# A four-layer forward pass on one core: the timetable of the engines' parts rewritten

## What was changed

Only the table changes. A slot in it may now have a decimal: parts of one engine in one slot are ordered by it (before, by the order in which the rows are written). The function `row` records it, and each slot is sorted at the end. Nearly all rows are written out with new slots; the parts themselves, their semaphores and the fixed work of a slot stay. `HELD` and the bank rule stay, so banks follow from the new order.

```diff
@@ -276,95 +276,99 @@
 
         PLAN = {eng: [[] for _ in range(SLOTS)] for eng in ("PE", "ACT", "DVE", "POOL", "SP")}
 
-        def row(piece, r, ahead, first=0, **slots):
+        def row(piece, r, ahead, **slots):
             for eng, where in slots.items():
                 for k, j in enumerate(where):
-                    PLAN[eng][j].append((piece, r, ahead, first + k))
-
-        for j0, r, ahead, outs, res in ((0, 1, -1, (8, 9, 10, 11), (10, 12)), (HALF, 0, 0, (74, 75, 77, 78), (76, 79))):
-            row("d_turn", r, ahead, PE=[j0 + 2, j0 + 4, j0 + 5, j0 + 6])
-            row("i_turn", 1 - r, 0, PE=[j0 + 3, j0 + 5, j0 + 6, j0 + 7], ACT=[j0 + 4, j0 + 6, j0 + 7, j0 + 8])
-            row("d_gate", r, ahead, DVE=[j0 + 3, j0 + 5, j0 + 6, j0 + 7])
-            row("d_out", r, ahead, PE=outs, DVE=res)
-
-        UNIT = [11 + 3 * gu for gu in range(NG * NU)]
+                    PLAN[eng][int(j)].append((j, piece, r, ahead, k))
+
+        row("d_turn", 1, -1, PE=[4, 4.2, 4.3, 6.1])
+        row("i_turn", 0, 0, PE=[4.1, 5, 6, 7], ACT=[4, 6, 7, 10])
+        row("d_gate", 1, -1, DVE=[5, 6, 6, 6])
+        row("d_out", 1, -1, PE=[7, 7, 8, 8], DVE=[7, 11])
+        row("a_score", None, 1,
+            PE=[11, 11, 12, 12, 14, 14, 15, 15, 17, 17.2, 18, 18, 20, 20, 21, 21, 23, 23, 24, 24, 26.1, 26.2, 27.1, 27.2, 29, 29, 30.1, 30.2, 32, 32, 33, 33.2, 35.1, 35.2, 36, 36, 38, 38, 39, 39, 41, 41, 42, 42.1, 44.1, 44.2, 45, 45],
+            ACT=[11, 12, 12, 13, 14, 15, 15, 16.1, 17, 18, 18, 19.1, 20, 21, 21, 22, 23, 24, 24, 25, 26, 27.2, 27.3, 28.1, 29, 30.1, 30.2, 31, 32.1, 33, 33, 34, 35, 36, 36, 37, 38, 39, 39, 40, 41.2, 42, 42, 43.2, 44, 45, 45, 46])
+        row("p_in", 1, 0, PE=[13, 16, 19.1, 22], ACT=[14, 16, 19, 22])
+        row("q_stat", None, -1, ACT=[20], DVE=[14, 19, 19])
+        row("a_mask", None, 1, POOL=[14, 15, 20, 24, 25, 29, 32, 35, 37, 41, 45, 46])
...
+        row("p_conv", 1, 0, DVE=[16, 16, 16, 17, 17, 17, 20, 20, 20, 23, 23, 23])
+        row("a_weigh", None, 1, PE=[17.1, 19, 22, 26, 27, 31.1, 35, 37, 40.1, 44, 46, 48])
...
+        row("p_dt", 1, 0, PE=[33.3, 37, 40, 42.2], ACT=[34, 37, 41.1, 43.1], DVE=[36, 38, 41, 44], POOL=[36, 39, 42, 44])
+        row("p_du", 1, 0, ACT=[41, 43, 46, 52.2])
...
+        row("z_in", 0, 0, PE=[47, 47, 49, 51], ACT=[48, 51, 52, 52.1])
         row("a_onturn", None, 1, PE=[53, 53], ACT=[54, 54])
...
+        row("a_wo", None, 1, PE=[55, 57], DVE=[56, 57])
...
         row("f_turn", None, 1, PE=[63, 63], ACT=[64, 64])
+        row("i_turn", 1, 0, PE=[64, 68.2, 69.1, 70.1], ACT=[67, 69.1, 70, 70])
+        row("d_turn", 0, 0, PE=[65, 68, 69, 70])
         row("f_rest", None, 1, DVE=[65, 65, 66, 66])
-        row("f_gate", None, 1, PE=[67, 67, 68, 68, 69, 70], ACT=[68, 68, 69, 69, 70, 71])
...
-        row("f_up", None, 1, PE=[71, 72, 73, 74, 75, 76], DVE=[73, 73, 74, 75, 76, 77])
-        row("f_down", None, 1, PE=[78, 80, 82, 84], DVE=[81, 86])
...
-        row("m_x", None, 1, POOL=[91])
-        row("m_turn", None, 1, PE=[94, 94], ACT=[95, 95])
-
-        row("q_stat", None, -1, DVE=[20, 22, 23], ACT=[26])
...
-        row("q_quant", None, -1, DVE=[66, 67, 67, 68, 69, 70], POOL=[71, 72, 73])
...
-        for i in range(NT):
-            j = 88 + 6 * i
-            row("q_gate", None, -1, first=2 * i, PE=[j, j + 1], ACT=[j + 1, j + 2])
...
-            row("q_up", None, -1, first=2 * i, PE=[j + 3, j + 4], DVE=[j + 4, j + 6])
-            row("q_hquant", None, -1, first=QHEAD * i, DVE=[j + 6, j + 6, j + 6, j + 7, j + 7, j + 8])
-            row("q_htail", None, -1, first=QTAIL * i, POOL=[j + 8, j + 9, j + 9])
-            row("q_hturn", None, -1, first=2 * i, PE=[j + 10, j + 10], ACT=[j + 11, j + 11])
-            row("q_down", None, -1, first=i, PE=[j + 12], DVE=[j + 13])
-
...
-        row("z_in", 0, 0, PE=[46, 47, 48, 50], ACT=[47, 48, 49, 51])
...
-        row("z_in", 1, 0, PE=[77, 79, 81, 83], ACT=[78, 80, 82, 84])
...
-
...
-        row("a_weigh", None, 1, PE=[j + 5 + (gu % NU == 0) for gu, j in enumerate(UNIT)])
-        row("a_score", None, 1, PE=[j + c for j in UNIT for c in (0, 0, 1, 1)], ACT=[j + c for j in UNIT for c in (0, 1, 1, 2)])
-        row("a_mask", None, 1, POOL=[j + 3 for j in UNIT])
-        row("a_sums", None, 1, ACT=[j + 6 for j in UNIT[NU - 1::NU]], PE=[j + 7 for j in UNIT[NU - 1::NU]], DVE=[j + 8 for j in UNIT[NU - 1::NU]])
-
-        for j0, j, r, ahead in ((13, 30, 1, 0), (97, 107, 0, 1)):
-            late = (0, 3, 6, 9) if r else (0, 2, 4, 6)
-            row("p_in", r, ahead, PE=[j0 + c for c in late], ACT=[j0 + c + 1 - r for c in late])
-            row("p_conv", r, ahead, DVE=[j0 + c + 2 - r for c in late for k in range(PAD)])
...
-            late = (4, 7, 10, 13) if r else (4, 5, 6, 7)
-            row("p_dt", r, ahead, PE=[j + c for c in late], ACT=[j + c + 1 - r for c in late], DVE=[j + c + 2 - r for c in late],
-                POOL=[j + c + 3 for c in late])
...
-
...
-        row("l_O", 0, 0, SP=[14])
...
+        row("f_gate", None, 1, PE=[67, 67, 68.1, 68.3, 69.2, 70.3], ACT=[68, 68, 69, 69.2, 70, 71])
+        row("d_gate", 0, 0, DVE=[67, 69, 69, 70.2])
...
+        row("q_quant", None, -1, DVE=[69, 70, 70.1, 71, 72.2, 73], POOL=[77, 80, 81])
+        row("f_up", None, 1, PE=[70.2, 71, 72.2, 73, 73, 75], DVE=[72, 72.1, 74.1, 74.2, 74.3, 76])
+        row("d_out", 0, 0, PE=[72, 72.1, 73, 74], DVE=[74, 75])
+        row("z_in", 1, 0, PE=[76, 77, 79, 82], ACT=[76, 79, 82, 82])
+        row("f_down", None, 1, PE=[80, 81, 83, 85], DVE=[81, 86])
+        row("m_stat2", None, 1, ACT=[86.1], DVE=[82, 86, 86])
...
+        row("m_norm2", None, 1, ACT=[88], DVE=[87])
...
+        row("m_x", None, 1, POOL=[87])
+        row("q_gate", None, -1, PE=[88, 89, 94.1, 95, 100, 102, 106, 108], ACT=[89, 91, 95, 96, 101, 102, 107, 109])
+        row("q_up", None, -1, PE=[91, 92, 97, 98.2, 103, 104.2, 109, 110.1], DVE=[92.1, 94, 98, 100, 104, 106, 110, 112])
...
+        row("q_hquant", None, -1,
+            DVE=[94, 94, 94, 95, 95, 96, 100, 100, 100, 101.1, 101.2, 102, 106, 106, 106, 107, 107, 108, 112, 112, 112, 113, 113.1, 114])
+        row("p_in", 0, 1, PE=[96, 99, 101.1, 103], ACT=[98, 100, 102, 104])
+        row("q_htail", None, -1, POOL=[96, 96, 96, 102, 103, 103, 109, 110, 110, 116, 116, 116])
+        row("q_hturn", None, -1, PE=[98, 98.1, 104, 104.1, 110, 110.2, 116, 116], ACT=[99, 99, 105, 105, 110, 112, 117, 117])
+        row("p_conv", 0, 1, DVE=[98, 98, 98, 100, 100, 100, 103, 103, 103, 105, 105, 105])
+        row("q_down", None, -1, PE=[101, 106, 112.1, 118], DVE=[101, 109.1, 113.3, 121])
...
+        row("a_stat", None, 2, ACT=[113], DVE=[107, 109, 112])
...
+        row("p_dt", 0, 1, PE=[111, 112, 113, 115], ACT=[112, 114, 114, 115], DVE=[113.2, 114, 115, 117], POOL=[114, 115, 117, 118])
+        row("p_du", 0, 1, ACT=[114, 121, 121, 124])
...
+        row("a_k", None, 2, PE=[120, 120], ACT=[122, 122])
+        row("store", None, -1, SP=[120])
+        row("a_v", None, 2, PE=[123, 127], DVE=[127, 127])
+        row("a_q", None, 2, PE=[124, 124], ACT=[125, 125])
+        row("l_Z", 0, 0, SP=[1])
+        row("l_g0", None, 1, SP=[4])
+        row("l_U", 1, 0, SP=[13])
+        row("l_X", 1, 0, SP=[14])
...
+        row("l_O", 0, 0, SP=[33])
...
         row("l_d0", None, 1, SP=[57])
...
-        row("l_g1", None, -1, SP=[85])
-        row("l_O", 1, 0, SP=[81])
...
+        row("l_Z", 1, 0, SP=[72])
+        row("l_O", 1, 0, SP=[78])
+        row("l_d1", None, -1, SP=[79])
+        row("l_g1", None, -1, SP=[88])
+        row("l_x", None, 2, SP=[102])
         row("l_attn", None, 2, SP=[111])
...
+
+        for plan in PLAN.values():
+            for j in range(SLOTS):
+                plan[j] = [part[1:] for part in sorted(plan[j], key=lambda part: part[0])]
```

More of the change, by code:

```diff
@@ new lines, in block_kernel @@
+        row("p_in", 1, 0, PE=[13, 16, 19.1, 22], ACT=[14, 16, 19, 22])
[3 more added lines that the diff above has]
+        row("a_weigh", None, 1, PE=[17.1, 19, 22, 26, 27, 31.1, 35, 37, 40.1, 44, 46, 48])
+        row("a_sums", None, 1, PE=[23, 34, 42.3, 51], ACT=[23, 33, 41.3, 51.1], DVE=[25, 35, 44, 52])
+        row("q_norm", None, -1, ACT=[60], DVE=[26])
@@ L291, in block_kernel @@
+        row("a_qmask", None, 1, ACT=[27, 27.1, 30, 30.3])
+        row("p_silu", 1, 0, ACT=[28])
+        row("p_x", 1, 0, PE=[30, 31], ACT=[32])
+        row("p_c", 1, 0, PE=[33.1], DVE=[33])
+        row("p_dt", 1, 0, PE=[33.3, 37, 40, 42.2], ACT=[34, 37, 41.1, 43.1], DVE=[36, 38, 41, 44], POOL=[36, 39, 42, 44])
+        row("p_du", 1, 0, ACT=[41, 43, 46, 52.2])
+        row("p_rows", 1, 0, SP=[42])
+        row("z_in", 0, 0, PE=[47, 47, 49, 51], ACT=[48, 51, 52, 52.1])
         row("a_onturn", None, 1, PE=[53, 53], ACT=[54, 54])
-        row("a_wo", None, 1, PE=[55, 56], DVE=[57, 58])
@@ L293, in block_kernel @@
-        row("f_stat", None, 1, DVE=[58, 59, 59], ACT=[60])
-        row("f_norm", None, 1, DVE=[61], ACT=[62])
```

(96 more changed lines are left out.)

## The computation

```python
# x: (16, 512, 256) float32
x = x + linear_attention(norm(x))      # 16 heads, scores squared and causally masked, divided by their sum
x = x + int8_ffn(norm(x))              # 256 -> 768 -> 256, silu(gate) * up, integer weights
x = x + bidirectional_mamba(norm(x))   # per direction: u, z = x @ Win; conv of 4 taps; silu;
                                       #   B, C, dt = u @ Wx ...; dt = softplus(dt @ Wdt + bdt)
                                       #   h[t] = exp(dt A) h[t-1] + dt u B[t];  y[t] = C[t] . h[t]
                                       #   (16 states, 512 channels); y = (y + D u) * silu(z); y @ Wout
x = x + fp4_ffn(norm(x))               # 256 -> 704 -> 256, inputs, hidden values and weights quantised in blocks of 16
```

## Where the time went without the edit

| | |
|---|---|
| time, median of 3 runs | 6933.95 us (6899.48 to 6969.27) |
| the profiled execution | 6937.52 us, span 6935.8 us |
| TensorE (PE) busy, weight loads (PEld) beside it | 5245.0 us (76%), 3287.9 us |
| VectorE (DVE), ScalarE (ACT), GpSimd (POOL) busy | 4746.4, 4128.6, 4905.2 us |
| mean granted TensorE clock | 0.803 |
| chain that ended last | PE 41%, issue 19%, POOL 18%, DVE 10%, ACT 9%, DMA 2% |

### Profiler output for the unedited kernel

One profiled execution on the slowest core, in us unless ns is written; L12 is line 12 of the kernel. 1 busy time (PEld: TensorE's weight loads), 2 busy tenths in 40 slices (PEclk: granted clock), 3 DMA queues, 4 the chain that ended last, 5 costly groups with the idle time before them and its releaser, 6 DMA issues.

```text
span 6935.8 us, 82733 instructions
## 1 busy us (share of the span) xinstructions
PE 5245.0 (76%) x21900; PEld 3287.9 (47%) x21900; DVE 4746.4 (68%) x6116; ACT 4128.6 (60%) x6696; POOL 4905.2 (71%) x3914
## 2 busy tenths in 40 slices
PE   3786877878777777877878777777877878787665
PEld 2344454444545445454444545444454544545444
DVE  3258577675867767587676867767586776767774
ACT  1366565665666566566666656566566666656563
POOL 0177777777777777677777777777777777777784
PEclk6678788787888878788788888878788887878777
DMA  3011111011111111111111111111111111111110
GB/s 107 25 33 45 42 50 48 30 55 36 45 52 48 45 33 44 44 50 48 38 53 38 45 44 49 45 33 56 36 47 50 45 48 34 43 44 46 36 47 25
DMA packets 152792, 308.76 MB, mean 45 GB/s; under 512 B 20870, under 2 KB 58310, under 8 KB 149926
## 3 DMA queue, kind: packets, MB, share of 16 engines
q1 hardware_dynamic: 152278, 302.80, 13.6%
HBM read 285.90 MB, written 16.84 MB: 44 GB/s over the span
## 4 chain that ended last, share of the span: by engine, by line
PE 41%; issue 19%; POOL 18%; DVE 10%; ACT 9%; DMA 2%; POOLq 0%; SPq 0%; DVEq 0%; ACTq 0%
PE psum L1303 9%; POOL arena_m L719 9%; PE psum L1493 8%; POOL arena_m L730 5%; PE psum L1347 3%; PE psum L1473 3%; PE psum L1426 3%; PE psum L1363 2%; DVE arena_m L1160 2%; PE psum L1418 2%; PE psum L1318 2%; DVE arena_m L1210 2%; POOL arena_a L677 2%; PE psum L1448 1%; PE psum L1435 1%
## 5 line engine op out<-in xcount | busy, mean ns | idle before, releaser
L719 POOL TENSOR_TENSOR arena_m<-bS,arena_m 128x512 f32<-128x512 f32 x2048 | 2599.3, 1285 | 183.2 <-PE psum L1493 155.3
L1210 DVE TENSOR_TENSOR_SCAN arena_m<-psum,arena_m 128x512 f32<-128x512 f32 x2048 | 2448.4, 1210 | 345.4 <-ACT psum L939 170.2
L1493 PE MATMUL psum<-ident,arena_m 128*128 128x128 f32 x8192 | 1524.6, 323 | 661.3 <-DVE arena_m L1221 285.3
L730 POOL TENSOR_TENSOR arena_m<-arena_m,hc 128x512 f32<-128x512 f32 x1024 | 1307.3, 1277 | 1009.6 <-ACT hc L947 829.4
L1493 PEld LDWEIGHTS psum<-ident,arena_m 128*128 128x128 f32 x8192 | 1166.0, 167 | 1413.7 <-issue 738.4
L939 ACT ACTIVATE psum<-arena_m,Aneg 128x512 f32<-128x512 f32 x2048 | 1397.6, 689 | 389.9 <-DVE arena_m L1210 375.3
L1221 DVE SCALAR_TENSOR_TENSOR arena_m<-psum,Ct,arena_m 128x512 f32<-128x512 f32 x1024 | 750.5, 733 | 512.4 <-PE psum L1493 511.0
L1303 PE MATMUL psum<-arena_a 64*128 64x512 f32 (+3 forms) x2048 | 895.3, 568 | 227.9 <-DVE arena_m L1176 127.1
L947 ACT ACTIVATE hc<-psum,Ct 128x512 f32<-128x512 f32 x1024 | 693.9, 678 | 362.9 <-PE psum L1493 278.7
L811 ACT ACTIVATE arena_a<-psum 128x384 f32<-128x384 f32 (+1 forms) x768 | 400.8, 524 | 547.2 <-PE psum L1303 546.6
L1303 PEld LDWEIGHTS psum<-arena_a 64*128 64x128 f32 x2048 | 411.8, 230 | 589.7 <-issue 288.1
(11 more groups left out here) (151 smaller groups left out, 7374.3 us busy)
## 6 DMA issues: line engine op xcount, KB each, us to landing
bS<-brow SPq DMA_DIRECT2D x512, 256.0 KB, 3.3
wB<-kept_B SPq DMA_DIRECT2D x16, 1408.0 KB, 6.2
wU<-kept_U SPq DMA_DIRECT2D x32, 512.0 KB, 4.1
wZ<-kept_Z SPq DMA_DIRECT2D x32, 512.0 KB, 5.1
wO<-kept_O SPq DMA_DIRECT2D x32, 512.0 KB, 4.5
wA<-kept_A SPq DMA_DIRECT2D x16, 768.0 KB, 6.8
wB<-kept_B SPq DMA_DIRECT2D x16, 768.0 KB, 4.3
wA<-kept_A SPq DMA_DIRECT2D x16, 640.0 KB, 4.8
```

What stands on the lines that cost most here:

```text
L719: pool.tensor_tensor(hb[s % HBS][:, m, :], bS[:, s % 2, :], du[r][:, m, :], ALU.mult).then_inc(m_dbu.sem, 1)
L730: pool.tensor_tensor(yT[:, 2 + i, :], yT[:, 2 + i, :], hc[:, i, :], ALU.add).then_inc(m_yl.sem, 1)
L1210: dve.tensor_tensor_scan(v, EB[j % EBS], v, 0.0, ALU.mult, ALU.add).then_inc(m_scan.sem, 1)
L1493: ins = pe.transpose(HT[pos % 2][:, m * P:(m + 1) * P], hb[s % HBS][:, m, i * P:(i + 1) * P], ident[:, :])
```

## On the chip

The kernel now needs 3.0% less time.

| | before | after |
|---|---|---|
| time, median | 6941.76 us (4 runs, 6899.48 to 6969.27) | 6724.73 us (4 runs, 6712.84 to 6731.3) |
| ratio, 95% interval | | 0.9695 [0.9664, 0.9726] |
| profiled execution, its span | 6937.52 us, 6935.8 us | 6731.3 us, 6729.6 us |
| mean granted TensorE clock | 0.803 | 0.829 |

What follows compares the result with a forecast made beforehand. No engine's work alone was taken to bound the kernel, but in-order queues stopping at semaphores, with TensorE the fullest. Sum: 6934 - 135 (idle time won) + 40 (weight load) = 6839 us; predicted 6840 us, range 6690 to 6965.

Steps and rivals of the forecast that it cites:

- a quarter of 541 us: TensorE's idle time before scores (227.9 us), hidden-value transposes (216.2) and gate/up products (97.3): a quarter, 135 us, counted as won.
- The last feed-forward: A loose stretch of each item, with TensorE, the fullest engine, busy 39 of 55 and 40 of 60 us.
- The load of the next weights: Behind the integer feed-forward's down product, now ending at slot 85: two slots instead of three, 2.5 us per item, 40 us.
- The case for a slower kernel: Removed waits return in full, load stands out whole, GpSimd held at the residual sum four slots earlier; about 7045 us, chance 0.17.

## Afterwards

### Why the prediction was right in direction and too small

**The direction, and the range.** The forecast was 6840 us with a range of 6690 to 6965; the kernel took 6724.73 us. Faster was right, but the forecast gain of 94 us is less than half of what came, 6933.95 to 6724.73, 209 us. That the time still lies in the range is luck: the gain came out of TensorE's busy time, for which the sum has no term.

**The main cause.** The new order of the attention's parts keeps TensorE at its full clock for longer: of each item, TensorE works 87.1 us at half clock instead of 122.9. Half of the 35.8 us less is 17.9 us; with the same matmuls TensorE's busy time per item fell by 15.8 us (322.3 to 306.5), its idle time stayed (90.7 and 91.6), and the item became 14.9 us shorter. With the attention's rows alone the kernel took 6710 us (0.9699), with all other rows alone 6960 us (1.004). In the attention, 44 of the 128 slots of an item, TensorE works 133 of 150 us, so that its speed is nearly the stretch's speed. These slots became 14.3 us shorter: 11.7 us by the clock, 3.2 us because part of an output projection now runs ahead of them, with 0.6 us more idle.

**That the clock causes it and doesn't merely follow** is shown by the old table with 44 needless transposes per item, put into the slots where a score waits for the reader of a PSUM bank, the instruction that empties it: 6808 us, 0.9841. TensorE's busy time per item fell by 2.2 us although it had more to do. Its idle time fell by 5.8 us, its work at half clock by 15.3 us, worth 7.7; less the added work of 4.4 to 7.3 us that makes 6.2 to 9.1 us, and the item became 8.0 us shorter. Within one run of the new kernel the items agree: of thirteen, the two with most half-clock time (133 and 140 us) took 403 and 404 us with 89 to 90 us of idle TensorE, two with 109 us took 396 us with 93 to 94 us of idle.

The Trainium skill, page "TensorE: Matmul & The Clock Gate", section "HAM oscillation — how this bites in real kernels", prices throttled time at half of it. By that price the 35.8 us are worth 17.9 us; the measured 15.8 us agree to within 2.1 us. The Trainium skill, page "TensorE: Matmul & The Clock Gate", section "A second HAM failure mode: psum-queue depth-cycling", tells of a kernel that cycles through PSUM banks, idles briefly between groups of matmuls and so swings between the two clocks. The trace here agrees: waits of 1.96 and 2.89 us for a bank's reader were each followed by 10.2 us at half clock.

**The step that failed: the idle time was to fall, and a quarter of 541 us was counted.** The 541 us of idle time ahead of three TensorE lines (the scores, the transposes of the quantised hidden values, the gate and up products) became 565 us, not 406, and TensorE's idle time in the whole run went from 1691 to 1702 us. The waits for the readers of the step sizes and the convolution did shrink (127.1 to 74.5 and 70.1 to 27.5 us), as reasoned; waits for the squares on ScalarE (27.8 to 79.4) and for the quantiser's tail on GpSimd (198.9 to 217.4) came in their place. A wait was priced at its own length. In the attention it can cost that length and half of the work at the lower clock that follows: a wait of 2 us there was followed by 10.2 us at half clock, by estimate 2 and 5 us. The forecast took TensorE's busy time for a constant, and it fell by 217 of the run's 5245 us.

**The stretch was the wrong one.** The last feed-forward was named as a loose one to win in. It did get shorter, 141.0 to 135.9 us between slots 88 and 128, but the slots beside it became longer by 4.5 us (52 to 88 from 102.1 to 104.9, 0 to 8 from 19.6 to 21.3), and a kernel with all rows new but the attention's took 6960 us, 0.4% more than before. There was most idle time, 42.1 us of an item, and of it only 1.4 us went.

**The costs.** The load of the next weights, which gets a slot less, was counted with 40 us. TensorE waited for it 5.5 us in the whole run, 13.3 before: the cost was not there. The case for a slower kernel, about 7045 us, had GpSimd held 16 times for 6 to 8 us at the residual sum; that gives 7030 to 7062 us without any share for the load, and lies above the forecast's own range. GpSimd's wait at that sum did grow (63.3 us, all of it one wait at the start of the run, to 135.5 us, with about 4.8 us at each later item), and no engine's wait for that sum shows in the trace. What all the changes outside the attention cost together is 0.4%.

**What stays open.** Total idle time in the attention doesn't decide the clock: it is 17.2 us before and 17.8 us after. It lies in more and shorter pieces (10.6 waits of over 0.3 us per item with a mean of 1.6 us before, 13.2 with 1.3 after), but no run varied that alone, and of two waits of 1.73 us in one item one was followed by half clock and one was not. With the attention's rows alone, 5.9 of the 15.4 us that an item lost lie in the slots behind the attention (52 to 88), and no run shows why. Nor is it one row's doing: the readers of the step sizes and convolution alone gave 0.9921; with the scores' rows 0.982; with the attention's other rows in place of the scores' 1.0092; all of the attention's rows together 0.9699.

### What to carry to other kernels

Where TensorE is nearly full, look at its granted clock beside its busy time: a short wait for the reader of a bank can cost more in matmuls at half clock behind it than it lasts (here, by estimate, 5 us behind a wait of 2 us), and a kernel can get faster with TensorE idle for just as long. Before a timetable is changed, price a stretch's waits by what the clock does after them; and to learn whether the clock matters, put needless matmuls into the waits and leave the order as it is. Move readers together with the work that they stand in line with, and cut a new table into its stretches to see which part pays.

### What was not expected of the hardware

A TensorE without a gap can run at half speed: 10.2 of 10.2 us busy at a granted clock of 0.50, right behind a wait of 1.96 us. And added work can shorten a kernel: 704 needless transposes in the run (44 in each of 16 items) took 1.6% off its time.
